# Two attention blocks on one core: how the negated row maxima are added to the scores, four 32-row products at the end of a step in place of two pairs of 64-row products inside it

## The chip, the cores and the metric

The kernel runs on one core of a Trainium2 chip. The metric is the device time of one execution in microseconds (us), lower is better. A core has a matrix engine, TensorE (PE in the profile, its weight loads PEld), a vector engine, VectorE (DVE), a scalar engine, ScalarE (ACT), GpSimd (POOL), and SyncE (SP), which issues the DMAs here.

## What is computed

Two attention blocks, one after the other, over 8 images of 512 channels and 32 x 32 = 1024 positions. Each block is a group norm, projections to q, k and v, 8 heads of attention of width 64 over the 1024 positions, an output projection, and a residual. The first block has a layer norm before the residual. Cut to what matters:

```python
x = _group_norm(hidden_states, gn_gamma, gn_beta)
q = x @ wq.T + bq
k = x @ wk.T + bk
v = x @ wv.T + bv
scores = jnp.einsum('bhid,bhjd->bhij', q * scale, k)
probs = jax.nn.softmax(scores.astype(jnp.float32), axis=-1)
ctx = jnp.einsum('bhij,bhjd->bhid', probs, v)
out = _layer_norm(ctx @ wo.T + bo, ln_gamma, ln_beta)
hout = jnp.einsum('oc,bct->bot', proj_w, hout) + proj_b[:, None]
return out + residual
```

The softmax needs, for each query, the maximum of its scores over all keys, which is subtracted before the exponential. The change is about how that maximum gets into the scores.

## The kernel before

All is float32. The products for projections and scores run in fp32r (one pass of the engine), with each operand split in a high and a low part, so that one product becomes three: high x high, low x high, high x low. The products of the probabilities with v, the output projection and the transposes run in plain fp32.

The body handles one image in one block, and there are 8 + 8 = 16 of them. A body has 8 **units**: a pair of heads (4 pairs) times a half of the queries (512). A unit has 4 **steps** (`STEPS`), and a step takes two key tiles of 128 keys, 2s and 2s + 1. In each step PE issues, in the order that the Python code writes:

- `max_step(i, u + 1, 2 * s)`: a pair of 64-row products (head 0 on rows 0 to 63 of the array, head 1 on rows 64 to 127) of 128 queries and 512 keys, of the **next** unit, into `max_ps`. It exists for the maxima alone. DVE reduces it in `row_max` (L816), 1 of 8 per unit. `max_ps` is single: `max_step` m waits on `max_done` until DVE has reduced product m - 1 (L448).
- `score_step`: for both key tiles `products` (L470), which is three pairs of 64-row products each into two of the four banks of `scores_ps`, and `less_max` (L477), a pair of 64-row products which adds the negated maxima: `one_rows` is one in rows 0 and 64 and zero elsewhere, and `m_rows` holds the maxima of head 0 in row 0 and of head 1 in row 64. The end of each pair raises `s_acc`, on which the exponential on ACT waits (`exp_step`, L659).
- `max_step(i, u + 1, 2 * s + 1)`, the second pair of the next unit.
- in some steps a projection tile of 12 products of 128 rows (L395), then two `value_step` of the step before (L499: fp32, 128 rows by 64 columns), in step 1 the sums of the exponentials (L507), and at the end of a unit `max_rows` (L458), which transposes the maxima of the next unit.

Unit 7 has no next unit in the body and so no `max_step`. The next image's unit 0 is done in the tail of the body, between output tiles (L526) and v tiles (L437).

The maxima travel so: DVE writes the 8 half maxima of a unit, `both_halves` (L822) takes the smaller of the two negated halves into `neg_max` (columns 0 and 64 of 65), PE transposes that in `max_rows` (65 rows out), ACT copies it to `m_rows` (`take_max`, L649), and the first `less_max` of the unit waits on that (`m_done`).

ACT exponentiates both heads of a key tile in one instruction into a ring of four (`e`, `RING`); POOL adds them up (L1005, L1008); `products` of a key tile waits for the exponential two tiles before it (L464), as it writes the same banks.

Each engine takes its instructions in the order of the code; a wait holds up all that is behind it on that engine.

Of the kernel before, what the change touches and what calls it, by code (L numbers as in the profile page):

```python
# [7 lines left out]
ALU = mybir.AluOpType  # L8
ACT = mybir.ActivationFunctionType
AX_X = mybir.AxisListType.X  # L10

P = 128
B, C, T = 8, 512, 1024
HEADS, D = 8, 64
# [7 lines left out]
STEPS = KT // 2  # L22
RING = 4
ADDS = KT - 1
MAXES = 2 * HALF // P
QUERY_TILES = HALF // P
OUT_TILES = 8
# [27 lines left out]
def key_half(u, s):  # L55

    return K_STEPS.index(s) if u % 2 == 0 and u < UNITS - 2 and s in K_STEPS else None
# [26 lines left out]
def attention_blocks(nc, x, out, middle, weights, wv_in, wo_in, columns, rows, constants):  # L84
    with ExitStack() as ctx_:
        def sb(name, shape, dt=F32):
            return ctx_.enter_context(nc.sbuf_tensor(name, shape, dt))
# [14 lines left out]
        one_rows = sb("one_rows", [P, P], F32R)  # L102
        identity, group_mean, ones = consts[:, 0:P], consts[:, P:2 * P], consts[:, 2 * P:2 * P + D]
# [11 lines left out]
        m_rows = sb("m_rows", [P, 2, HALF], F32R)  # L115
# [3 lines left out]
        e = sb("e", [P, RING, 2, HALF])  # L119
        e_sum = sb("e_sum", [P, 2, 2, HALF])  # L120
        inv_sum = sb("inv_sum", [P, 2, HALF])
        neg_max = sb("neg_max", [P, QUERY_TILES, D + 1])
        half_max = sb("half_max", [P, 2, QUERY_TILES, 2])
        heads_out = sb("heads_out", [P, CT, T])
        x_res = sb("x_res", [P, 2, HALF])
# [25 lines left out]
        scores_ps = psum("scores_ps", [P, 4, HALF])  # L151
# [3 lines left out]
        work_ps = psum("work_ps", [P, HALF])  # L155
# [6 lines left out]
        s_acc = count("s_acc", KT * UNITS)  # L162
# [9 lines left out]
        m_done = count("m_done", UNITS)  # L172
# [10 lines left out]
        max_both = count("max_both", UNITS)  # L183
# [29 lines left out]

        block = ctx_.enter_context(nc.Block())
        LOW, TOP = slice(0, D), slice(D, P)
        OWN = (LOW, TOP)

        def columns_of(tile, n=P):
            return slice(tile * n, (tile + 1) * n)
# [152 lines left out]
        def _(pe):  # L372
# [68 lines left out]
            def max_step(i, u, m):  # L441

                half, it = m // QUERY_TILES, m % QUERY_TILES
                if m == 0:
                    pe.wait_ge(q_high_done.sem, q_high_done.at(i, u + 1))
                if it == 0:
                    pe.wait_ge(k_high_done.sem, k_high_done.at(i, 2 * (u // 2) + half + 1))
                pe.wait_ge(max_done.sem, max_done.at(i, MAXES * u + m))  # L448
                for head in range(2):
                    mm = pe.matmul(max_ps[:, head, :], q_high[OWN[head], u % 2, columns_of(it)],  # L450
                                   k_high[OWN[head], u // 2 % 2, columns_of(half, HALF)], start=True, stop=True)
                mm.then_inc(max_acc.sem, 1)

            def max_rows(i, u):
                pe.wait_ge(max_both.sem, max_both.at(i, u + 1))
                fill_work((m_done, m_done.at(i, u + 1)))
                for it in range(QUERY_TILES):
                    mm = pe.transpose(work_ps[0:D + 1, columns_of(it)], neg_max[:, it, :], identity)  # L458
                mm.then_inc(mt_acc.sem, 1)

            def products(i, u, jt):

                ring, pair, keys = u % 2, u // 2 % 2, columns_of(jt)
                pe.wait_ge(exp_done.sem, exp_done.at(i, max(KT * u + jt - 1, 0)))  # L464
                if jt == 0:
                    pe.wait_ge(k_low_done.sem, k_low_done.at(i, 2 * (u // 2) + 2))
                    pe.wait_ge(q_low_done.sem, q_low_done.at(i, u + 1))
                for n, (k_part, q_part) in enumerate(((k_high, q_high), (k_low, q_high), (k_high, q_low))):
                    for head in range(2):
                        pe.matmul(scores_ps[:, 2 * (jt % 2) + head, :], k_part[OWN[head], pair, keys],  # L470
                                  q_part[OWN[head], ring, :], start=n == 0, stop=False)

            def less_max(i, u, jt):
                if jt == 0:
                    pe.wait_ge(m_done.sem, m_done.at(i, u + 1))
                for head in range(2):
                    mm = pe.matmul(scores_ps[:, 2 * (jt % 2) + head, :], one_rows[OWN[head], :],  # L477
                                   m_rows[OWN[head], u % 2, :], start=False, stop=True)
                mm.then_inc(s_acc.sem, 1)

            def score_step(i, u, s):
                first, second = 2 * s, 2 * s + 1
                products(i, u, first)
                if s:
                    less_max(i, u, first)
                products(i, u, second)
                if s == 0:
                    less_max(i, u, first)
                less_max(i, u, second)

            def value_step(i, u, jt):
                pe.wait_ge(exp_done.sem, exp_done.at(i, KT * u + jt + 1))
# [43 lines left out]
            def body(i, layer, following):  # L536

                more = following is not None
                work_user[:] = [(m_done, m_done.at(i, 1))]
                pe.wait_ge(v_done.sem, v_done.at(i, KT))  # L540
                last_out = y_done if layer == 0 else out_done
                pe.wait_ge(last_out.sem, last_out.at(i, 0))
                for u in range(UNITS):
                    last = u == UNITS - 1
                    for s in range(STEPS):
                        if not last:
                            max_step(i, u + 1, 2 * s)
                        score_step(i, u, s)
                        if not last:
                            max_step(i, u + 1, 2 * s + 1)  # L550
                        half = key_half(u, s)
                        if half is not None:
                            k_tile(i, layer, u // 2 + 1, half)
                        if s == Q_STEP and u + 2 < UNITS:
                            q_tile(i, layer, u + 2)
                        if more and (u, s) == MEANS_AT:
                            group_means(i + 1)
                        if more and (u, s) == VARS_AT:
                            group_vars(i + 1)
                        if s:  # L560
                            value_step(i, u, 2 * s - 2)
                            value_step(i, u, 2 * s - 1)
                        elif u:
                            value_step(i, u - 1, KT - 2)
                            value_step(i, u - 1, KT - 1)
                        if s == SUM_STEP and u:
                            sum_step(i, u - 1)
                        if s == STEPS - 1 and not last:
                            max_rows(i, u + 1)
                if more:  # L570
                    k_tile(i + 1, following, 0, 0, first=True)
                value_step(i, UNITS - 1, KT - 2)
                value_step(i, UNITS - 1, KT - 1)
                if more:
                    k_tile(i + 1, following, 0, 1)
                    q_tile(i + 1, following, 0)
                sum_step(i, UNITS - 1)
                if more:
                    q_tile(i + 1, following, 1)
                for n in range(OUT_TILES + 1):  # L580
                    if n < OUT_TILES:
                        out_tile(i, layer, n, more)
                    if more and n in BEHIND:
                        max_step(i + 1, 0, BEHIND[n])
                        v_tile(i + 1, following, BEHIND[n])
                    if layer == 0 and n >= 1:
                        token_turn(i, n - 1)
                if more:
                    max_rows(i + 1, 0)
# [21 lines left out]
        def _(act):  # L611
# [34 lines left out]
            def take_max(i, u):  # L646
                act.wait_ge(mt_acc.sem, mt_acc.at(i, u + 1))
                act.wait_ge(s_acc.sem, s_acc.at(i, max(KT * (u - 1), 0)))
                nc.scalar.activation(m_rows[0:D + 1, u % 2, :], work_ps[0:D + 1, :], ACT.Copy).then_inc(m_done.sem, 1)  # L649

            def exp_step(i, u, jt):
                act.wait_ge(s_acc.sem, s_acc.at(i, KT * u + jt + 1))
# [91 lines left out]
        def _(dve):  # L744
# [74 lines left out]
            def both_halves(i, u):  # L819
                dve.wait_ge(max_done.sem, max_done.at(i, MAXES * (u + 1)))  # L820
                dve.wait_ge(mt_acc.sem, mt_acc.at(i, u))
                nc.vector.tensor_reduce(neg_max[:, :, 0:D + 1:D], half_max[:, :, :, :].rearrange("p a t h -> p t h a"),  # L822
                                        AX_X, ALU.min).then_inc(max_both.sem, 1)

            def invert(i, u, part):
                if part == 0:
# [145 lines left out]
        def _(pool):  # L972
# [5 lines left out]
            nc.gpsimd.memset(minus_half[:, :], -0.5)  # L978
            nc.gpsimd.memset(neg_max[:, :, :], 0.0).then_inc(zeroed, 1)
            pool.wait_ge(zeroed, 3)  # L980
            for row in (0, D):
                op = nc.gpsimd.memset(one_rows[row:row + 1, :].bitcast(F32), 1.0)
            op.then_inc(zeroed, 1)
            pool.wait_ge(zeroed, 4)
# [117 lines left out]
```

## Time and profile before

| what | value |
|---|---|
| runs (3), median (lowest to highest) | 4327.94 us (4326.52 to 4329.61) |
| profiled execution, its own time | 4323.7 us |
| its span | 4321.9 us |
| granted TensorE clock, mean over the span | 0.981 of full speed |
| PE busy | 4152.4 us, 96% of the span |
| DVE, POOL, ACT busy | 59%, 56%, 38% |
| instructions | 60534 |

How to read it: the profile lists one execution. A row of the timeline gives the start, the duration, the engine, the line of the kernel, the output and the inputs by name, the shape, and how many instructions were merged; a bracket at its end gives the idle time of the engine ahead of it, and what ended that. A matmul's listed duration runs past the start of the next one, since they are pipelined: what a pair of products costs is the distance from its start to the start of what follows. Two products with the same start (x2) run side by side on the two halves of the array.

### The profile page before, as it was taken

The page shows a single profiled execution, that of the slowest core. Times are in us where ns is not written, and L with a number is a line of the kernel's source. Part 1 is how long each engine was busy: PE and PEld are TensorE (multiplying, and loading weights), DVE is VectorE, ACT ScalarE, POOL GpSimd, SP SyncE. Part 2 cuts the span into 40 slices and gives each one's busy share as a digit, 9 for nine tenths or more (in the row PEclk, how much of TensorE's full clock was granted, in tenths as well). Part 3 has the DMA queues.
Part 4 walks back from the last instruction along what each step waited for, and adds up shares of the span by engine and source line. Part 5 has one row for each costly group of instructions (what it writes and reads, how often), then busy time and mean ns, then how long its engine had stood idle before and what let it go on. Part 6 is the DMA issues. An engine that isn't in the chain of part 4 may idle for free.

```text
span 4321.9 us, 60534 instructions
## 1 busy us (share of the span) xinstructions
PE 4152.4 (96%) x21312; PEld 2351.6 (54%) x21312; DVE 2568.9 (59%) x3118; ACT 1640.4 (38%) x2069; POOL 2411.4 (56%) x1162
## 2 busy tenths in 40 slices
PE   8999999999999999999899999999999999999999
PEld 5555555555555555555455555555555555555554
DVE  5665666656566565666666556465564655646554
ACT  3434424344244352434434334243341434424243
POOL 3646736457265572755636547374573646736375
PEclk9999999999999999999999999999999999999999
DMA  2011010110100101001110010101001010010101
GB/s 80 20 35 38 18 50 20 32 38 20 50 20 26 44 20 50 20 24 60 32 59 25 30 40 20 49 20 38 31 20 49 20 47 32 10 54 15 49 1 35
DMA packets 108766, 145.48 MB, mean 34 GB/s; under 512 B 6848, under 2 KB 72512, under 8 KB 108224
## 3 DMA queue, kind: packets, MB, share of 16 engines
q1 hardware_dynamic: 108480, 141.51, 10.3%
q8 instruction: 199, 3.26, 0.3%
q14 instruction: 87, 0.71, 0.1%
HBM read 107.93 MB, written 33.55 MB: 33 GB/s over the span
## 4 chain that ended last, share of the span: by engine, by line
PE 89%; DVE 4%; issue 3%; ACT 3%; POOL 1%; DMA 0%; ACTq 0%; DVEq 0%; SPq 0%; POOLq 0%
PE acc_ps L499 21%; PE scores_ps L470 14%; PE work_ps L395 14%; PE scores_ps L526 10%; PE scores_ps L437 9%; PE max_ps L450 8%; PE scores_ps L477 5%; PE scores_ps L395 3%; PE work_ps L507 3%; PE work_ps L458 2%; DVE xn L783 1%; DVE half_max L816 1%; DVE g_dev L764 1%; ACT x_in L629 1%; ACT e L659 1%
## 5 line engine op out<-in xcount | busy, mean ns | idle before, releaser
L1008 POOL TENSOR_TENSOR e_sum<-e_sum,e 128x1024 f32<-128x1024 f32 x768 | 1868.3, 2433 | 440.6 <-ACT e L659 400.3
L816 DVE TENSOR_REDUCE half_max<-max_ps 128x2 f32<-128x1024 f32 x1024 | 1252.9, 1224 | 911.6 <-PE max_ps L450 910.5
L659 ACT ACTIVATE e<-scores_ps 128x1024 f32<-128x1024 f32 x1024 | 997.2, 1022 | 724.6 <-PE scores_ps L477 708.3
L499 PE MATMUL acc_ps<-e,v 128*64 128x512 f32 x4096 | 1017.3, 618 | 0.0
L1005 POOL TENSOR_TENSOR e_sum<-e 128x1024 f32<-128x1024 f32 x128 | 306.9, 2398 | 973.8 <-ACT e L659 973.8
L395 PE MATMUL work_ps<-xn,wqk 128*128 128x512 f32 x2496 | 639.7, 404 | 9.9 <-DVE xn L783 9.9
L450 PE MATMUL max_ps<-k_high,q_high 64*128 64x512 f32 x2048 | 478.9, 463 | 124.5 <-DVE half_max L816 84.7
L395 PEld LDWEIGHTS work_ps<-xn,wqk 128*128 128x128 f32 x2496 | 455.9, 190 | 190.7 <-issue 91.3
L499 PEld LDWEIGHTS acc_ps<-e,v 128*64 128x64 f32 x4096 | 252.6, 138 | 476.0 <-issue 452.6
L450 PEld LDWEIGHTS max_ps<-k_high,q_high 64*128 64x128 f32 x2048 | 195.6, 187 | 540.3 <-issue 303.9
L829 DVE RECIPROCAL inv_sum<-inv_sum 128x128 f32<-128x128 f32 x512 | 450.9, 920 | 59.8 <-ACT inv_sum L671 59.8
L470 PE MATMUL scores_ps<-q_high,k_high 64*128 64x512 f32 x2048 | 414.8, 401 | 0.5 <-ACT e L659 0.5
L470 PE MATMUL scores_ps<-q_low,k_high 64*128 64x512 f32 x2048 | 410.0, 395 | 0.0
L470 PE MATMUL scores_ps<-q_high,k_low 64*128 64x512 f32 x2048 | 408.0, 394 | 0.0
L437 PE MATMUL scores_ps<-wv,xn 128*128 128x512 f32 x1536 | 389.7, 402 | 0.0
L477 PE MATMUL scores_ps<-m_rows,one_rows 64*128 64x512 f32 x2048 | 388.1, 394 | 0.0
L437 PEld LDWEIGHTS scores_ps<-wv,xn 128*128 128x128 f32 x1536 | 278.3, 188 | 87.8 <-issue 29.3
L649 ACT ACTIVATE m_rows<-work_ps 65x512 fp32r<-65x512 f32 x128 | 76.0, 593 | 604.0 <-PE work_ps L458 604.0
L677 ACT ACTIVATE y_out<-work_ps,cols 128x128 f32<-128x128 f32 x256 | 96.2, 455 | 376.0 <-PE work_ps L533 376.0
L1014 POOL TENSOR_TENSOR heads_out<-heads_out,inv_sum 128x512 f32<-128x512 f32 x128 | 180.3, 1409 | 99.8 <-DVE inv_sum L829 99.8
L1020 POOL TENSOR_TENSOR ln_rstd<-ln_var,minus_half 128x1 f32<-128x1 f32 x64 | 38.3, 598 | 352.2 <-DVE ln_var L853 352.2
L470 PEld LDWEIGHTS scores_ps<-q_high,k_high 64*128 64x128 f32 x2048 | 195.3, 186 | 67.3 <-ACT e L659 38.3
(83 smaller groups left out, 3345.5 us busy)
## 6 DMA issues: line engine op xcount, KB each, us to landing
x_in<-middle SPq DMA_DIRECT2D x64, 512.0 KB, 3.4
x_in<-in_x SPq DMA_DIRECT2D x56, 512.0 KB, 3.6
x_res<-in_x SPq DMA_DIRECT2D x64, 256.0 KB, 3.1
middle<-y_out SPq DMA_DIRECT2D x64, 256.0 KB, 2.5
x_res<-middle SPq DMA_DIRECT2D x64, 256.0 KB, 3.2
out<-y_out SPq DMA_DIRECT2D x64, 256.0 KB, 2.0
heads_out<-in_x SPq DMA_DIRECT2D x4, 512.0 KB, 6.1
wo<-in_wo SPq DMA_DIRECT2D x2, 1024.0 KB, 8.0
```

The costliest lines, as they stand in the source:

```text
L395: mm = pe.matmul(dst, wqk[:, pair, which, w_part, columns_of(kt)], xn[:, x_part, kt, columns_of(half, HALF)], start=kt == 0 and n == 0, st ...
L437: mm = pe.matmul(scores_ps[:, 2 * (jt % 2), :], xn[:, x_part, kt, columns_of(jt)], wv[:, w_part, kt, :], start=kt == 0 and n == 0, stop=kt ...
L450: mm = pe.matmul(max_ps[:, head, :], q_high[OWN[head], u % 2, columns_of(it)], k_high[OWN[head], u // 2 % 2, columns_of(half, HALF)], star ...
L470: pe.matmul(scores_ps[:, 2 * (jt % 2) + head, :], k_part[OWN[head], pair, keys], q_part[OWN[head], ring, :], start=n == 0, stop=False)
L477: mm = pe.matmul(scores_ps[:, 2 * (jt % 2) + head, :], one_rows[OWN[head], :], m_rows[OWN[head], u % 2, :], start=False, stop=True)
L499: mm = pe.matmul(acc_ps[OWN[head], :], v[:, jt, at:at + D], e[:, jt % RING, head, :], start=jt == 0, stop=jt == KT - 1)
L526: mm = pe.matmul(scores_ps[:, 1 + 2 * (n % 2), :], lhs, rhs, start=kt == 0, stop=kt == CT - 1)
L659: nc.scalar.activation(e[:, jt % RING, :, :], scores_ps[:, 2 * (jt % 2):2 * (jt % 2) + 2, :], ACT.Exp)\
L816: nc.vector.tensor_reduce(half_max[:, half, it, :], max_ps[:, :, :], AX_X, ALU.max, negate=True)\
L829: nc.vector.reciprocal(place, place).then_inc(inv_done.sem, 1)
L1005: nc.gpsimd.tensor_tensor(total, e[:, 0, :, :], new, ALU.add).then_inc(sum_done.sem, 1)
L1008: nc.gpsimd.tensor_tensor(total, total, new, ALU.add).then_inc(sum_done.sem, 1)
```

## The change

`less_max` moves out of the middle of the block to its end, behind the second `max_step`, and does both key tiles at once: four products of 32 rows, one on each quarter of the array's rows, for head 0 and head 1 and the two key tiles. For that, `m_rows` and `one_rows` now have their rows at 0, 32, 64 and 96: `neg_max` has 97 columns, filled by two reductions on DVE in place of one, the transposes put out 97 rows, and ACT copies 97. `score_step` is gone; its two `products` stand in the body.

```diff
-        neg_max = sb("neg_max", [P, QUERY_TILES, D + 1])
+        neg_max = sb("neg_max", [P, QUERY_TILES, TOP_ROW + 1])
...
+        QUADS = [slice(QUAD * g, QUAD * g + QUAD) for g in range(4)]
...
-                    mm = pe.transpose(work_ps[0:D + 1, columns_of(it)], neg_max[:, it, :], identity)
+                    mm = pe.transpose(work_ps[0:TOP_ROW + 1, columns_of(it)], neg_max[:, it, :], identity)
...
-            def less_max(i, u, jt):
-                if jt == 0:
+            def less_max(i, u, s):
+
+                if s == 0:
                     pe.wait_ge(m_done.sem, m_done.at(i, u + 1))
-                for head in range(2):
-                    mm = pe.matmul(scores_ps[:, 2 * (jt % 2) + head, :], one_rows[OWN[head], :],
-                                   m_rows[OWN[head], u % 2, :], start=False, stop=True)
-                mm.then_inc(s_acc.sem, 1)
-
-            def score_step(i, u, s):
-                first, second = 2 * s, 2 * s + 1
-                products(i, u, first)
-                if s:
-                    less_max(i, u, first)
-                products(i, u, second)
-                if s == 0:
-                    less_max(i, u, first)
-                less_max(i, u, second)
+                for jt in range(2):
+                    for head in range(2):
+                        rows = QUADS[2 * head + jt]
+                        mm = pe.matmul(scores_ps[:, 2 * jt + head, :], one_rows[rows, :], m_rows[rows, u % 2, :],
+                                       start=False, stop=True)
+                    mm.then_inc(s_acc.sem, 1)
...
                         if not last:
                             max_step(i, u + 1, 2 * s)
-                        score_step(i, u, s)
+                        products(i, u, 2 * s)
+                        products(i, u, 2 * s + 1)
                         if not last:
                             max_step(i, u + 1, 2 * s + 1)
+                        less_max(i, u, s)
...
-                nc.scalar.activation(m_rows[0:D + 1, u % 2, :], work_ps[0:D + 1, :], ACT.Copy).then_inc(m_done.sem, 1)
+                nc.scalar.activation(m_rows[0:TOP_ROW + 1, u % 2, :], work_ps[0:TOP_ROW + 1, :], ACT.Copy).then_inc(m_done.sem, 1)
...
-                nc.vector.tensor_reduce(neg_max[:, :, 0:D + 1:D], half_max[:, :, :, :].rearrange("p a t h -> p t h a"),
-                                        AX_X, ALU.min).then_inc(max_both.sem, 1)
+                halves = half_max[:, :, :, :].rearrange("p a t h -> p t h a")
+                nc.vector.tensor_reduce(neg_max[:, :, 0:TOP_ROW:D], halves, AX_X, ALU.min)
+                nc.vector.tensor_reduce(neg_max[:, :, QUAD:TOP_ROW + 1:D], halves, AX_X, ALU.min)\
+                    .then_inc(max_both.sem, 1)
```

How the instructions stand on PE in one step (unit 0, step 1), before. `max_ps` is the product for the next unit's maxima, the rows with `one_rows` are `less_max`; a row without a product is a register instruction.

```order
L450 MATMUL max_ps<-k_high,q_high 128x512 [waits max_done]
L450 MATMUL max_ps<-k_high,q_high 128x512
...
L470 MATMUL scores_ps<-q_low,k_high 128x512 x2
L477 MATMUL scores_ps<-m_rows,one_rows 128x512 x2
L464 REGISTER_ALU
L470 MATMUL scores_ps<-q_high,k_high 128x512 [waits exp_done]
...
L477 MATMUL scores_ps<-m_rows,one_rows 128x512 x2
L448 REGISTER_ALU
L450 MATMUL max_ps<-k_high,q_high 128x512 [waits max_done]
L450 MATMUL max_ps<-k_high,q_high 128x512
L499 MATMUL acc_ps<-e,v 64x512 [waits ctx_raw,v_done,exp_done]
```

The same step on PE with the change (its lines have shifted: L454 is `max_step`, L474 `products`, L484 `less_max`, L496 `value_step`):

```order
L454 MATMUL max_ps<-k_high,q_high 128x512 [waits max_done]
L454 MATMUL max_ps<-k_high,q_high 128x512
...
L474 MATMUL scores_ps<-q_low,k_high 128x512 x2
L468 REGISTER_ALU
L474 MATMUL scores_ps<-q_high,k_high 128x512 [waits exp_done]
...
L474 MATMUL scores_ps<-q_low,k_high 128x512 x2
L452 REGISTER_ALU
L454 MATMUL max_ps<-k_high,q_high 128x512 [waits max_done]
L454 MATMUL max_ps<-k_high,q_high 128x512
L484 MATMUL scores_ps<-m_rows,one_rows 128x512 x4
L496 MATMUL acc_ps<-e,v 64x512 [waits ctx_raw,v_done,exp_done]
```

Between the two `max_step` of a step stand now six pairs of products where eight stood, and all four products with `one_rows` stand behind the second `max_step`, which waits on `max_done`.

## Rows read from the trace of the kernel before

**Rows 1.** The page: busy time of each engine, and the chain by engine.

```profile
PE 4152.4 (96%) x21312; PEld 2351.6 (54%) x21312; DVE 2568.9 (59%) x3118; ACT 1640.4 (38%) x2069; POOL 2411.4 (56%) x1162
PE 89%; DVE 4%; issue 3%; ACT 3%; POOL 1%; DMA 0%; ACTq 0%; DVEq 0%; SPq 0%; POOLq 0%
```

**Rows 2.** Groups by line, whole span: busy us, mean ns of one, idle before.

```profile
L816 DVE TENSOR_REDUCE half_max<-max_ps 128x2 f32<-128x1024 f32 x1024 | 1252.9, 1224 | 911.6 <-PE max_ps L450 910.5
L477 PE MATMUL scores_ps<-m_rows,one_rows 64*128 64x512 f32 x2048 | 388.1, 394 | 0.0
L822 DVE TENSOR_REDUCE neg_max<-half_max 128x8 f32<-128x16 f32 x128 | 22.0, 172 | 4.4
```

**Rows 3.** Timeline of PE in one step (unit 6, step 1): start us, us.

```profile
1039.75 0.50 PE L450 MATMUL max_ps<-k_high,q_high 64*128 64x512 f32 x2
1040.08 0.40 PE L470 MATMUL scores_ps<-q_high,k_high 64*128 64x512 f32 x2
1040.32 0.39 PE L470 MATMUL scores_ps<-q_high,k_low 64*128 64x512 f32 x2
...
1041.47 0.39 PE L470 MATMUL scores_ps<-q_low,k_high 64*128 64x512 f32 x2
1041.70 0.39 PE L477 MATMUL scores_ps<-m_rows,one_rows 64*128 64x512 f32 x2
1041.93 0.40 PE L450 MATMUL max_ps<-k_high,q_high 64*128 64x512 f32 x2
1042.26 1.94 PE L499 MATMUL acc_ps<-e,v 128*64 128x512 f32 x8
```

**Rows 4.** Timeline of DVE, ACT and PEld in the same step.

```profile
1040.29 1.22 DVE L816 TENSOR_REDUCE half_max<-max_ps 128x2 f32<-128x1024 f32 x1 [1.07 <-PE max_ps L450]
1041.30 1.94 ACT L659 ACTIVATE e<-scores_ps 128x1024 f32<-128x1024 f32 x2 [0.83 <-PE scores_ps L477]
1041.70 0.19 PEld L450 LDWEIGHTS max_ps<-k_high,q_high 64*128 64x128 f32 x2
```

**Rows 5.** Timeline, unit 0, step 1: a second max product that waited for DVE.

```profile
69.95 1.21 DVE L816 TENSOR_REDUCE half_max<-max_ps 128x2 f32<-128x1024 f32 x1
71.22 0.50 PE L450 MATMUL max_ps<-k_high,q_high 64*128 64x512 f32 x2 [0.42 <-DVE half_max L816]
71.65 0.65 PE L499 MATMUL acc_ps<-e,v 128*64 128x512 f32 x2
71.77 1.23 DVE L816 TENSOR_REDUCE half_max<-max_ps 128x2 f32<-128x1024 f32 x1 [0.60 <-PE max_ps L450]
```

**Rows 6.** Timeline of PE in a tail: a lone 64-row pair between 128-row products.

```profile
1088.83 0.59 PE L526 MATMUL scores_ps<-wo,heads_out 128*128 128x512 f32 x1
1089.35 0.50 PE L450 MATMUL max_ps<-k_high,q_high 64*128 64x512 f32 x2
1089.78 3.06 PE L437 MATMUL scores_ps<-wv,xn 128*128 128x512 f32 x12
1092.68 0.59 PE L526 MATMUL scores_ps<-wo,heads_out 128*128 128x512 f32 x1
```

**Rows 7.** Timeline of PE: the long wait of a body, in unit 5, step 1.

```profile
1016.67 0.80 PE L450 MATMUL max_ps<-k_high,q_high 64*128 64x512 f32 x2 [4.40 <-DVE half_max L816]
1017.40 1.12 PE L499 MATMUL acc_ps<-e,v 128*64 128x512 f32 x2
```

**Rows 8.** Who waited for whom, PE: us in total, times, longest.

```profile
PE max_ps L450 <- DVE half_max L816: 84.7, 41, 4.5
PE scores_ps L470 <- ACT e L659: 0.5, 1, 0.5
```

**Rows 9.** Timeline of PE in unit 7, whose steps have no max product.

```profile
1068.45 0.41 PE L470 MATMUL scores_ps<-q_low,k_high 64*128 64x512 f32 x2
1068.68 0.41 PE L477 MATMUL scores_ps<-m_rows,one_rows 64*128 64x512 f32 x2
1069.02 0.65 PE L499 MATMUL acc_ps<-e,v 128*64 128x512 f32 x2
```

More of the change, by code:

```diff
@@ L24 @@
 ADDS = KT - 1
+QUAD = P // 4
+TOP_ROW = 3 * QUAD
 MAXES = 2 * HALF // P
@@ L980, in _ @@
             pool.wait_ge(zeroed, 3)
-            for row in (0, D):
+            for row in range(0, P, QUAD):
                 op = nc.gpsimd.memset(one_rows[row:row + 1, :].bitcast(F32), 1.0)
```

## The prediction, made before the changed kernel was run

> **What bounds the kernel now.** First the page: PE is busy for 96% of the span and makes 89% of the chain that ended last [rows 1]. So what counts is each start-to-start distance on PE, and each wait that stands in its queue. Then the groups by line: the products with the negated maxima are 2048, so 512 steps of four [rows 2]. Then one step in time, read by distances between starts. Inside a run of 64-row pairs a pair costs 0.23 us (1040.32 to what follows, or 1041.47 to 1041.70 to 1041.93); the first pair behind 128-row work costs 0.33 (1039.75 to 1040.08), and so does the last pair ahead of such work (1041.93 to 1042.26) [rows 3]. A switch of the array between 64-row and 128-row products thus costs 0.10 at each side. A lone pair between two kinds of 128-row work pays both: 0.43 (1089.35 to 1089.78) [rows 6].
>
> The second thing to see is DVE. It reduces each max product in 1.22 us [rows 2], and `max_ps` is single, so the second max product of a step may not start before the first is reduced. In the step shown the first starts at 1039.75, its reduction at 1040.29 and ends at 1041.51 [rows 4]. The second product starts at 1041.93, and its weight load, which carries the wait, at 1041.70 [rows 3, 4]: the reduction was done only 0.19 ahead of that load. PE waited for this reduction 41 times in the whole run, 84.7 us [rows 8], and not in the ordinary step.
>
> **What the change removes on PE.** Two pairs of 0.23 in each of 512 steps, 0.46 a step. Both stand between the two max products in the 448 steps that have them (28 a body, 16 bodies; unit 7 has none). The order on PE shows it: six pairs between the two max products, where eight stood.
>
> **What it adds on PE.** One group of four 32-row products a step, between 64-row work and 128-row work. No such group is in the trace. Its lower bound is the distance of a pair inside a run, 0.23, if the four go side by side and 32 rows next to 64 are no switch. The nearest row is the lone pair, 0.43 [rows 6]: also one group, with other kinds of product on both sides. If the four go in two turns, it is 0.43 + 0.23 = 0.66, the upper bound. I take 0.43. The Trainium skill (TensorEngine Tiling, Key Properties) says that a change of the tiling mode, not merely of the tile, drains the engine, which speaks against this change. The rows agree for 64 against 128 rows (0.33 and 0.43 against 0.23); no row here shows 32 against 64. By that rule alone the sum below stands as it is; without it the first rival holds. Another page (TensorE: Matmul & The Clock Gate, Part 3, measured speedup) gives 3.07 times for four row tiles in place of 4; worked out from it, an estimate, the four would take 1.3 times one product, 0.07 us a step more, and the time would be near 4446.
>
> **The wait that comes up.** Without the 0.46, the second max product is due at 1041.47 and its weight load at 1041.24. But the reduction ends at 1041.51 still, as its start hangs on the first product alone. So PE now stops, in every ordinary step. What such a stop looks like is in the trace: the reduction ends at 71.16 (69.95 + 1.21), the product starts at 71.22, 0.06 later, and what follows with another shape starts 0.43 after that, at 71.65 [rows 5].
>
> **An ordinary step, summed.** From the first max product to the values: before, 1039.75 to 1042.26, 2.51 [rows 3]. After: 0.54 to the start of the reduction, 1.22 for it, 0.06 to the product, 0.43 to the group of four, 0.43 to the values: 2.68. That is 0.17 more; I take 0.16, as each start is good to 0.01 only and five of them are added here. In words: most of the 0.46 saved is given back to the wait, and the four products cost their 0.43 in the open.
>
> **Steps that are not ordinary.**
> - 41 second max products waited already [rows 8]. There the reduction's end sets the time before and after, nothing is saved ahead of it, and the group of four comes on top. For 15 of them, the long waits of unit 5 (4.40 us), the clock is low after the stop and a stopped pair takes 0.73 (1016.67 to 1017.40) [rows 7], so I take 0.73 for the group: 15 x 0.73 = 11 us. The other 26: 26 x 0.43 = 11 us.
> - Unit 7, 64 steps, no max product: 0.46 removed (the last pair 1068.68 to 1069.02 has the switch in it, which another now pays [rows 9]), 0.43 added: -0.03 x 64 = -2 us.
> - The first step of each body, 16: it starts behind another order of work. I take 0, with bounds of -0.46 to +0.43 each, -7 to +7 us.
> - That leaves 448 - 41 - 16 = 391 ordinary steps: 391 x 0.16 = 63 us.
>
> Sum: 63 + 11 + 11 - 2 = 83 us.
>
> **What I cost at nothing.** The second reduction into `neg_max`: 128 x 0.172 = 22 us on DVE [rows 2], which is busy 59%. It stands behind the last reduction of a unit and ahead of `max_rows`. Behind a stopped product DVE starts 0.55 after it (71.22 to 71.77) [rows 5], reduces for 1.23 and then needs two times 0.17, 2.12 in all. PE has the stopped product (0.43), the group of four (0.43) and the values (1.94) ahead of `max_rows`, 2.80. If that cover were gone, the second reduction would cost its 22 us. The 97 rows out of the transposes instead of 65, and ACT's copy of 97 in place of 65 partitions, change neither the number of columns that are streamed nor the elements per partition. The exponentials: the first of a step's two now starts at the end of the block, some 1.2 later. Two take 1.94 [rows 4]; `products` two tiles on come behind the values (1.94) and a max product (0.33), and the second of them 0.69 (three pairs) later still. From the start of the group of four PE comes to them after 0.43 + 1.94 + 0.33 = 2.70 and 3.39; the exponentials are done about 1.5 and 2.4 after it, if they start 0.5 behind it, as DVE does behind a product. Each has about 1 us to spare. PE waited for one once, 0.5 us, before [rows 8]. Only at the very end of the run, with nothing between the last group and the last values, does it show: about 1 us, once.
>
> The profiled execution took 4323.7 us, its span 4321.9; the runs shown are 4326.5 to 4329.6, so 3 to 6 above it, median 4.2 above. 4323.7 + 83 = 4406.7, and with 4 for the usual run 4411. I give **4410 us**, 1.9% slower. A measurement of this kernel tells about 0.2% (9 us) from no change.
>
> **Rivals.**
> - **No switch between 32 and 64 rows** (faster or the same). The four follow the second max product like one more pair. An ordinary step: 1.82 to the second product, 0.33 for it after its stop, 0.33 for the group with the switch to 128 rows: 2.48 in place of 2.51, -0.03 x 391 = -12. The 41 that waited: 26 x 0.23 + 15 x 0.4 = 12. Unit 7: -0.23 x 64 = -15. Together -15: **4313 us**. It decides where the group of four costs under 0.27 instead of 0.43, since 83 / 512 = 0.16. For it: both are part-array, row-tiled products of fp32r. Against it: every change of shape seen in rows 3, 5 and 6 costs.
> - **The four don't go side by side**, so the change doesn't do what it says: two turns, 0.23 more x 512 = 118, **4528 us**. For it: the trace shows two at a time, never four. Against it: the four write four different banks, from four different row ranges.
> - **Neither switch nor stop** (much faster): if PE's queue let the group of four or the weights go ahead of a waiting max product, or DVE came earlier, the saving would show whole, up to 0.23 x 512 = 118, **4210 us**. Against it: in rows 5 all behind the waiting product waits.
>
> **How the numbers follow.** My forecast gets 0.66: the wait is arithmetic on rows, the price of the group is the nearest row. Its own range, with the group at 0.43 plus or minus 0.07 (36 us) and the first steps plus or minus 7, is 4367 to 4453. The first rival gets 0.18, of which a half is more than 0.2% below 4328 and nearly all the rest within 0.2%; two turns 0.10; neither 0.06, spread from 4210 to 4310. The range, 4306 to 4453, takes in the forecast and nearly all of the first rival and leaves out the other two. Faster 0.09 + 0.06 = 0.15, same 0.08, slower 0.77.
>
> **What the changed profile would show.** PE's waits for the reduction go from 41 to well over 400, with some 0.3 us between the last pair of `products` and the second max product. The group of four starts with one start for all four, 0.43 behind a stopped product, and the values start 0.43 behind it. DVE's groups keep their durations, and `max_rows` waits for nothing new. The forecast is wrong if the second max product doesn't stop, or if the group costs near 0.23 (rival one) or 0.66 (rival two).

## The result, and the profile after

| | before | changed |
|---|---|---|
| median (15 runs each) | 4326.71 us | 4319.55 us |
| lowest to highest | 4323.14 to 4333.78 | 4315.32 to 4321.43 |
| ratio, 95% interval | | 0.9981, 0.9974 to 0.9989 |
| span of the profiled execution | 4321.9 us | 4319.2 us |
| granted TensorE clock, mean | 0.981 | 0.989 |

The change is 7 us faster, which is just within 0.2%. 4410 us was forecast, with a range from 4306 to 4453. The forecast of a clear loss was wrong. That the measured time lies inside the range is luck: the range reaches down to 4306 for the rival "No switch", and the rows below rule that rival out.

The surprise is that the ordinary step does what was forecast. The timeline of PE of the changed kernel in the same place as [rows 3], unit 6, step 1:

```profile
1036.83 0.50 PE L454 MATMUL max_ps<-k_high,q_high 64*128 64x512 f32 x2
1037.17 0.39 PE L474 MATMUL scores_ps<-q_high,k_high 64*128 64x512 f32 x2
...
1038.33 0.39 PE L474 MATMUL scores_ps<-q_low,k_high 64*128 64x512 f32 x2
1038.65 0.50 PE L454 MATMUL max_ps<-k_high,q_high 64*128 64x512 f32 x2
1039.08 0.51 PE L484 MATMUL scores_ps<-m_rows,one_rows 32*128 32x512 f32 x4
1039.52 0.65 PE L496 MATMUL acc_ps<-e,v 128*64 128x512 f32 x2
```

And of DVE and of the weight loads there:

```profile
1037.37 1.22 DVE L815 TENSOR_REDUCE half_max<-max_ps 128x2 f32<-128x1024 f32 x1 [1.50 <-PE max_ps L454]
1038.65 0.19 PEld L454 LDWEIGHTS max_ps<-k_high,q_high 64*128 64x128 f32 x2 [0.36 <-DVE half_max L815]
1039.08 0.19 PEld L484 LDWEIGHTS scores_ps<-m_rows,one_rows 32*128 32x128 f32 x4 [0.24 <-issue]
```

From the first max product to the values it is 1036.83 to 1039.52, 2.69 us, where the forecast had 2.68 and the step before 2.51 [rows 3]. The reduction ends at 1038.59, the second max product's weights load at 1038.65, 0.06 later, as in [rows 5]. The four 32-row products start together (x4) 0.43 behind the stopped product and cost 0.44 themselves: four go at once, and a switch between 64 and 32 rows costs here what one between 64 and 128 costs.

This stop does not show where the prediction looked for it. In the view of who waited for whom, PE's own wait went down; the weight load's count went up, 183 to 435 (a product's listed end runs past the next start, so a gap of 0.1 us on PE is covered in that view). Of before, then of the changed kernel, which answers to [rows 8]:

```profile
PEld max_ps L450 <- DVE half_max L816: 217.8, 183, 4.9
```

```profile
PEld max_ps L454 <- DVE half_max L815: 200.1, 435, 3.6
PE max_ps L454 <- DVE half_max L815: 39.9, 27, 3.2
```

PE's wait fell from 84.7 to 39.9 us although it now stops in every step. So one kind of wait has gone. It is the long one of unit 5, step 1 [rows 7]. In that place DVE computes the group norm's statistics of the next image, and the reduction on which PE waits stands behind them in its queue. DVE there, before:

```profile
1009.17 2.79 DVE L764 TENSOR_SCALAR g_dev<-bn,g_mean 128x4 f32<-128x4 f32 x4
1011.99 1.20 DVE L769 TENSOR_TENSOR g_sq<-g_dev 128x16 f32<-128x16 f32 x1
1013.22 2.26 DVE L771 SCALAR_TENSOR_TENSOR g_exp<-bn,g_sq 128x16 f32<-128x16 f32 x1
1015.41 1.21 DVE L816 TENSOR_REDUCE half_max<-max_ps 128x2 f32<-128x1024 f32 x1
```

and POOL beside it, before:

```profile
1009.54 2.39 POOL L1005 TENSOR_TENSOR e_sum<-e 128x1024 f32<-128x1024 f32 x1 [4.71 <-ACT e L659]
1011.89 1.27 POOL L1014 TENSOR_TENSOR heads_out<-heads_out,inv_sum 128x512 f32<-128x512 f32 x1
1013.12 4.76 POOL L1008 TENSOR_TENSOR e_sum<-e_sum,e 128x1024 f32<-128x1024 f32 x2
```

The same two engines in the changed kernel, DVE first:

```profile
1007.28 0.63 DVE L763 TENSOR_SCALAR g_dev<-bn,g_mean 128x4 f32<-128x4 f32 x4
1007.95 0.17 DVE L768 TENSOR_TENSOR g_sq<-g_dev 128x16 f32<-128x16 f32 x1
1008.15 0.17 DVE L770 SCALAR_TENSOR_TENSOR g_exp<-bn,g_sq 128x16 f32<-128x16 f32 x1
1009.00 1.22 DVE L815 TENSOR_REDUCE half_max<-max_ps 128x2 f32<-128x1024 f32 x1 [0.67 <-PE max_ps L454]
```

```profile
1008.55 2.40 POOL L1006 TENSOR_TENSOR e_sum<-e 128x1024 f32<-128x1024 f32 x1 [4.18 <-ACT e L658]
```

These DVE operations work on 4 to 16 numbers per partition. Where POOL is at work they end, one after the other, when a POOL instruction ends (1011.96, 1013.19, 1015.48 against POOL's 1011.93, 1013.16 and some 1015.5). Where POOL is idle the whole chain takes 1.04 us, 1007.28 to 1008.32. In the changed kernel it is through 0.23 us before POOL starts. Two shifts make this. In the step ahead of this one, the second max product now comes before `less_max`, and with it come its reduction and DVE's chain behind that. And the exponentials, on which POOL waits, now start behind that max product. The chain's start lies 0.37 ahead of POOL's (1009.17 to 1009.54) before, and 1.27 ahead (1007.28 to 1008.55) after.

The stop is not all that goes. Behind it, from the second max product to the next step, PE took 6.03 us before (1016.67 to 1022.70), at a mean granted clock of 0.51: nearly all of it at the lower of the two levels, 1.2 and 2.4 GHz, after PE had stood for 4.40 us. In the step ahead and in the step after it was 1.00. In the changed kernel the granted clock is 1.00 throughout this step, and the same stretch, with the four products in it, takes 3.59.

Where the time went, from the distances between the starts of the first max products of successive steps (and of successive max products in the tails) in the two traces, over the 15 bodies that are followed by another:

| place | forecast for it | measured |
|---|---|---|
| unit 5, step 1, all 15 bodies | +11 us | -106.8 us (12.5 to 5.4 us a step in the mean) |
| ordinary steps, 14 bodies (24 each, 336) | +54 (336 x 0.16) | +58.6 |
| unit 0, step 1, 14 bodies | +6 | +6.1 (5.06 to 5.50 a step) |
| unit 0, step 0, 14 bodies | 0 (-6 to +6) | +1.9 |
| unit 7 and tails, 14 bodies | -2 | +0.7 |
| the body that swaps weights (image 7 of the first block), without unit 5, step 1 | +7 | +27.8 |

The sum is -11.8 us; the first body starts 2.8 us later, and the last takes 6.3 longer, which makes the -2.7 between the spans. The 2.8 are no effect of the change as far as the traces tell: over all nine traces of this document the first body starts between 62.9 and 65.8 us, and in experiment 7, whose PE order is that of the change, at 63.5.

### The profile page after: what moved, and what is told of

It reads as the page before. It is cut to its first block, busy times and chain, and to the rows that moved or that the text cites. A ratio compares the mean times of both kernels' runs of the same rounds, so it can differ in the third digit from the quotient of the medians.

```text
span 4319.2 us, 60664 instructions
## 1 busy us (share of the span) xinstructions
PE 4194.7 (97%) x21312; PEld 2255.7 (52%) x21312; DVE 2477.7 (57%) x3246; ACT 1632.6 (38%) x2069; POOL 2414.0 (56%) x1164
## 4 chain that ended last, share of the span: by engine, by line
PE 95%; DVE 2%; issue 2%; POOL 1%; ACT 1%; DMA 0%; SPq 0%; DVEq 0%; POOLq 0%; ACTq 0%
PE acc_ps L496 22%; PE scores_ps L474 16%; PE work_ps L399 14%; PE scores_ps L523 10%; PE max_ps L454 10%; PE scores_ps L441 9%; PE scores_ps L484 5%; PE scores_ps L399 3%; PE work_ps L504 3%; PE work_ps L462 2%; POOL e_sum L1009 1%; DVE half_max L815 1%; PE work_ps L530 1%; DVE wqk L746 0%; ACT k_high L635 0%
## 5 line engine op out<-in xcount | busy, mean ns | idle before, releaser
L496 PE MATMUL acc_ps<-e,v 128*64 128x512 f32 x4096 | 997.5, 608 | 0.0
L454 PE MATMUL max_ps<-k_high,q_high 64*128 64x512 f32 x2048 | 516.2, 500 | 80.5 <-DVE half_max L815 39.9
L454 PEld LDWEIGHTS max_ps<-k_high,q_high 64*128 64x128 f32 x2048 | 193.8, 186 | 612.5 <-issue 397.0
L496 PEld LDWEIGHTS acc_ps<-e,v 128*64 128x64 f32 x4096 | 249.4, 136 | 434.9 <-issue 433.5
L474 PE MATMUL scores_ps<-q_high,k_high 64*128 64x512 f32 x2048 | 419.2, 405 | 0.5 <-ACT e L658 0.5
L474 PE MATMUL scores_ps<-q_low,k_high 64*128 64x512 f32 x2048 | 410.6, 397 | 0.0
L474 PE MATMUL scores_ps<-q_high,k_low 64*128 64x512 f32 x2048 | 407.9, 394 | 0.0
L648 ACT ACTIVATE m_rows<-work_ps 97x512 fp32r<-97x512 f32 x128 | 76.8, 600 | 589.4 <-PE work_ps L462 589.4
L484 PE MATMUL scores_ps<-m_rows,one_rows 32*128 32x512 f32 x2048 | 262.0, 501 | 0.0
L474 PEld LDWEIGHTS scores_ps<-q_high,k_high 64*128 64x128 f32 x2048 | 195.8, 187 | 75.8 <-ACT e L658 51.2
```

The costliest lines, as they stand in the source:

```text
L484: mm = pe.matmul(scores_ps[:, 2 * jt + head, :], one_rows[rows, :], m_rows[rows, u % 2, :], start=False, stop=True)
L496: mm = pe.matmul(acc_ps[OWN[head], :], v[:, jt, at:at + D], e[:, jt % RING, head, :], start=jt == 0, stop=jt == KT - 1)
```

## The experiments

The theory: the change costs some 0.17 us in each ordinary step, for the stop and the second switch, about 70 us, and pays with a collision of DVE's small operations with POOL's additions that it happens to undo. Rivals: the shorter products or PE's own order bring the gain, or the four are cheap and the stop alone costs. Each run has its own runs of the kernel before beside it, with medians of 4323.6 (first four) and 4325.61 us (last three).

### 1. The kernel before, POOL's addition held back

```diff
                     for jt in range(KT):
+                        if following is not None and (u, jt) == (MEANS_AT[0], 1):
+                            pool.wait_ge(gn_step.sem, gn_step.at(i + 1, 4))
                         sum_step(i, u, jt)
```

> The kernel before, with one wait more: in unit 5 of each body with a next image POOL's first addition waits until the group deviation on DVE is through. Theory (the changed kernel pays some 0.17 us in each ordinary step, and gets it back because its later exponentials keep POOL's additions off DVE's small group-statistics operations, about 7.4 us in each of 15 bodies): the long wait of unit 5, step 1 (12.8 us for the step) falls to about 5.3, 15 x 7.4 = 110 us less, near 4217 us, well below both kernels. Rival (the time came back through the order on PE itself, or through the shorter products): POOL's wait changes nothing, 4327, or costs up to 15 x 1 us.

Measured: 4226.1 us (4224.39 to 4227.58), ratio 0.9773, 0.976 to 0.9787. One wait more on POOL takes 97 us out. DVE and POOL in that place:

```profile
990.26 0.63 DVE L764 TENSOR_SCALAR g_dev<-bn,g_mean 128x4 f32<-128x4 f32 x4
990.92 0.18 DVE L769 TENSOR_TENSOR g_sq<-g_dev 128x16 f32<-128x16 f32 x1
991.13 0.17 DVE L771 SCALAR_TENSOR_TENSOR g_exp<-bn,g_sq 128x16 f32<-128x16 f32 x1
```

```profile
991.54 2.40 POOL L1005 TENSOR_TENSOR e_sum<-e 128x1024 f32<-128x1024 f32 x1 [5.63 <-DVE g_exp L771]
```

`gn_step` reaches 4 when the last operation of DVE's chain is through. The chain is whole at 0.63, 0.18 and 0.17, with POOL's start behind it, and the step takes 5.26 in place of 12.53 us in the mean: 109 us over 15 bodies. As PE's order is the same in both, the two parts of this can be told apart. From the first to the second max product it is 2.19 in place of 6.77, 69 us over 15 bodies: the stop. From there to the next step it is 3.06 in place of 5.76, 40 us: the same products, at a granted clock of 1.00 instead of 0.51 in the body of [rows 7]. Some 8 us are lost again: POOL's later start brings its additions over the second group statistic, where one DVE operation (L779) takes 2.25 us in place of 1.13 (medians) and step 3 of unit 5 takes 8.50 in place of 7.94. The rival falls: PE's order here is that of before, word for word.

### 2. The changed kernel, the chain put back into POOL's additions

```diff
-                        if more and (u, s) == MEANS_AT:
-                            group_means(i + 1)
                         if more and (u, s) == VARS_AT:
                             group_vars(i + 1)
                         if s:
...
                         elif u:
                             value_step(i, u - 1, KT - 2)
                             value_step(i, u - 1, KT - 1)
+                        if more and (u, s) == MEANS_AT:
+                            group_means(i + 1)
```

> The changed kernel, with the product of the group means moved on PE from ahead of the values of unit 5, step 0 to behind them (1.9 us later), so that DVE's group deviation falls into POOL's additions again. Theory: DVE's small operations take 1 to 2.4 us each again, step 1 of unit 5 grows by 5 to 9 us in 15 bodies, 75 to 135 us, near 4420. Rival (the gain comes from elsewhere): at most 15 x 1.9 = 29 us more, 4320 to 4349.

Measured: 4413.63 us (4411.73 to 4413.79), 94 us over the change. The DVE row, and POOL's two rows at the time:

```profile
1026.34 3.56 DVE L763 TENSOR_SCALAR g_dev<-bn,g_mean 128x4 f32<-128x4 f32 x4
```

```profile
1026.00 2.38 POOL L1006 TENSOR_TENSOR e_sum<-e 128x1024 f32<-128x1024 f32 x1 [4.18 <-ACT e L658]
1028.34 1.26 POOL L1015 TENSOR_TENSOR heads_out<-heads_out,inv_sum 128x512 f32<-128x512 f32 x1
```

Four operations that took 0.63 take 3.56, and are through at 1029.90, 0.30 behind the end of both of POOL's (1029.60). Unit 5, step 1 is back at 11.9 us in the mean. This is also what the change costs without its gift: 4413.63 lies within 4 us of the forecast. That closeness is in part luck: in this trace unit 5, step 1 is still 9 us under the kernel before, where +11 was forecast, and the body that swaps weights is 27 over it, where +7 was, and these two misses of 20 cancel.

### 3. The order of the change with two pairs of 64 rows

`m_rows`, `one_rows` and `less_max` as before; only the body's order is that of the change:

```diff
-                        score_step(i, u, s)
+                        products(i, u, 2 * s)
+                        products(i, u, 2 * s + 1)
                         if not last:
                             max_step(i, u + 1, 2 * s + 1)
+                        less_max(i, u, 2 * s)
+                        less_max(i, u, 2 * s + 1)
```

> The order of the change alone: less_max at the end of the block behind the second max product, but as two pairs of 64-row products with the maxima kept in rows 0 and 64. Theory: the stop at the second max product stays, and a step costs 1.82 + 0.33 + 0.23 + 0.33 = 2.71 against 2.68 of the change and 2.51 of before; unit 5's long wait is gone as in the change, since that comes from the order. So 0.03 x 512 = 15 us over the change, 4330 to 4340. Rival one (the four 32-row products are what saves): the time before plus 0.20 x 391 = 78, 4400. Rival two (a switch to 32 rows costs more than the rows show): below the change, under 4315.

Measured: 4319.97 us (4316.8 to 4322.94), the time of the change. PE in an ordinary step:

```profile
1030.52 0.50 PE L450 MATMUL max_ps<-k_high,q_high 64*128 64x512 f32 x2
1030.86 0.63 PE L477 MATMUL scores_ps<-m_rows,one_rows 64*128 64x512 f32 x4
1031.41 1.94 PE L499 MATMUL acc_ps<-e,v 128*64 128x512 f32 x8
```

From the stopped product to the values it is 0.89, two pairs without a switch between; in the change it is 0.87, one group with a switch (1038.65 to 1039.52). So the four side by side gain 0.02 to 0.03 a step over two pairs, and the rest of the change, its loss and its gain, is its order. Unit 5, step 1 is at 5.44 here. The forecast 15 us over the change was too much: ordinary steps cost 6 us more than in the change over 14 bodies, and unit 7 does not differ at all. The total doesn't show even the 6: the first steps of the bodies, the tails and the start of the run came out some 7 us lower in this trace, and they differ by several us between other traces too.

### 4. The four products ahead of the second max product

The changed kernel with POOL's wait of experiment 1, and:

```diff
                         products(i, u, 2 * s + 1)
+                        less_max(i, u, s)
                         if not last:
                             max_step(i, u + 1, 2 * s + 1)
-                        less_max(i, u, s)
```

> The four 32-row products ahead of the second max product, so that this has no stop, with POOL's wait of the first experiment so that unit 5 stays clear. Theory: three switches in place of two, a step is 0.33 + 5 x 0.23 + 0.33 + 0.43 + 0.43 = 2.67, as in the change: 4310 to 4330. Rival (the 0.17 is the stop alone, and the four are cheap): 0.17 x 391 = 66 us below the change, near 4253.

Measured: 4303.95 us (4301.92 to 4305.14). PE in an ordinary step:

```profile
1027.11 0.39 PE L474 MATMUL scores_ps<-q_low,k_high 64*128 64x512 f32 x2
1027.43 0.51 PE L484 MATMUL scores_ps<-m_rows,one_rows 32*128 32x512 f32 x4
1027.87 0.50 PE L454 MATMUL max_ps<-k_high,q_high 64*128 64x512 f32 x2
1028.30 1.94 PE L496 MATMUL acc_ps<-e,v 128*64 128x512 f32 x8
```

Now no max product of an ordinary step stops, and the step costs the same: 0.32, 0.44 and 0.43 for three switches. Over 14 bodies the ordinary steps cost 56.1 us more than before, with the stop 58.6. The rival, that the stop alone costs, falls. It is 6 us below its range for reasons outside the ordinary step: unit 0, step 1, where the reduction was waited for already, is back at 5.07 (6 us), and the swapping body loses 15 us in place of 28; the first steps of the bodies take 8 us more against that.

### 5. The swapping body: weights ahead of the exponentials

In the body that exchanges the weights, ACT rounds a piece (L616 after the change, L617 before) and DVE forms its low part (L746, before L747), twice a unit in the first units. Unit 1, step 2 in the changed kernel, DVE, POOL, ACT and the max products:

```profile
1988.40 2.63 DVE L746 SCALAR_TENSOR_TENSOR wv<-w_raw,wv 128x512 fp32r<-128x512 f32 x1 [2.49 <-ACT wv L616]
1990.95 1.21 DVE L815 TENSOR_REDUCE half_max<-max_ps 128x2 f32<-128x1024 f32 x1
```

```profile
1985.61 4.88 POOL L1009 TENSOR_TENSOR e_sum<-e_sum,e 128x1024 f32<-128x1024 f32 x2 [1.23 <-ACT e L658]
```

```profile
1984.51 1.94 ACT L658 ACTIVATE e<-scores_ps 128x1024 f32<-128x1024 f32 x2 [2.07 <-PE scores_ps L484]
1987.25 0.60 ACT L670 ACTIVATE inv_sum<-work_ps 128x512 f32<-128x512 f32 x1 [0.81 <-PE work_ps L504]
1987.74 0.62 ACT L616 ACTIVATE wv<-w_raw 128x512 fp32r<-128x512 f32 x1
```

```profile
1987.13 0.50 PE L454 MATMUL max_ps<-k_high,q_high 64*128 64x512 f32 x2
1992.22 0.49 PE L454 MATMUL max_ps<-k_high,q_high 64*128 64x512 f32 x2 [3.19 <-DVE half_max L815]
```

The same step before, where the first max product starts at 2002.07:

```profile
2003.34 1.52 DVE L747 SCALAR_TENSOR_TENSOR wv<-w_raw,wv 128x512 fp32r<-128x512 f32 x1 [2.06 <-ACT wv L617]
1999.41 4.90 POOL L1008 TENSOR_TENSOR e_sum<-e_sum,e 128x1024 f32<-128x1024 f32 x2 [1.45 <-ACT e L659]
2002.68 0.62 ACT L617 ACTIVATE wv<-w_raw 128x512 fp32r<-128x512 f32 x1
2006.05 0.49 PE L450 MATMUL max_ps<-k_high,q_high 64*128 64x512 f32 x2 [1.62 <-DVE half_max L816]
```

ACT comes to the weights behind `inv_sum`, which waits for PE's row sums, and does so 0.61 us behind the first max product in both kernels. DVE, which idles for it, starts 1.27 behind that product in both. What differs is POOL: its additions end 3.36 behind that product in the change (1990.49) and 2.24 before (2004.31), as the exponentials now come later. DVE's operation ends 0.54 behind POOL's addition in the change, 0.55 before, and PE, with two pairs fewer ahead, is at the second max product 0.46 sooner, so it waits 3.19 in place of 1.62. Behind the longer wait the granted clock is low too: from the stopped product to the next step, mean 0.61 over 4.37 us, where it was 1.00 over 2.29 before. The edit, in ACT's body, on the changed kernel:

```diff
+                        if swap and (u, s) in SWAP_AT:
+                            split_w(1, SWAP_AT.index((u, s)), w_raw[:, :])
                         exp_step(i, u, 2 * s)
                         exp_step(i, u, 2 * s + 1)
...
-                        if swap and (u, s) in SWAP_AT:
-                            split_w(1, SWAP_AT.index((u, s)), w_raw[:, :])
```

> The changed kernel, with ACT's rounding of the second block's weights moved ahead of the two exponentials of its step (it happens in the one body that swaps weights, image 7 of the first block). Theory: the 28 us that this body loses outside unit 5 come from ACT's rounding standing behind exponentials that now start later, so that DVE's half of it falls into POOL's additions and the next max product waits; moved ahead, 15 to 28 us come back, 4292 to 4305. Rival (they come from POOL alone, whatever ACT's order): within 5 us of the change.

Measured: 4287.85 us (4286.63 to 4288.85), 32 us below the change. For the q and k pieces DVE's operation still takes 1.93 us in the mean (1.91 in the change), and for the four v pieces 2.60 (1.66), so the collision with POOL is still there. What has gone is DVE's wait for ACT ahead of it, 20.4 us in all for the eight q and k pieces and 9.3 for the v pieces, of which none is left: DVE now stands in POOL's additions while it would have idled. In the step shown its operation ends 1.42 behind the first max product in place of 3.90, and PE waits 0.71. So an earlier start cures this without a change on POOL, and the rival, which said that ACT's order does not matter, falls. My theory falls in one part: the rows above show that the later exponentials delayed POOL's additions and not ACT's rounding. An edit to POOL alone in this place was not run. The size was 4 us past my range.

### 6. The kernel before with both edits

> The kernel before with POOL's wait of the first experiment and with the weights' rounding ahead of the exponentials. Theory: the swapping body had some 18 us of such waits before too (its steps 2 of units 1 to 6 take 1 to 3.5 us longer than in other bodies); part of it goes, 5 to 18 us below the first experiment, 4208 to 4221. Rival: no change from it, 4226.

Measured: 4208.84 us (4204.76 to 4210.68), ratio 0.973, 0.9717 to 0.9744. It is the fastest of all, 117 us below the kernel before and 111 below the change, with the 64-row products where they were. The weights' edit alone is worth 17 us here, near the upper end of what was expected: the swapping body lost time in this way before the change too.

### 7. The changed kernel with POOL's wait: the control

> The changed kernel with POOL's wait of the first experiment. Theory: POOL's first addition starts only after the group deviation there anyway, so nothing changes: within 8 us of the change, 4312 to 4328. Rival (POOL's wait gains something else in the first experiment, which the change would gain too): toward 4210.

Measured: 4319.87 us (4317.29 to 4320.99). The wait that takes 97 us out of the kernel before does nothing to the change, which has its gain already.

## Why the prediction was wrong

**What held.** The bound: PE's distances between starts. The price of the group of four, 0.43 forecast and 0.44 measured, with the switch to 32 rows; so "No switch" and "The four don't go side by side" are both out. The stop: the reduction's chain of 0.54, 1.22 and 0.06 sets the second max product. The ordinary step, 2.68 against 2.69, and its total, 54 against 58.6 us over 14 bodies. The max products of unit 0, step 1, which waited already: 0.43 forecast, 0.44 measured. What I costed at nothing (the second reduction into `neg_max`, the wider transposes) stayed near nothing: DVE's second reduction takes 0.16 us and PE's wait ahead of the transposes stayed at 13.5 us, behind the same releaser. Only the transposes themselves grew, with 97 rows from 0.58 to 0.61 us, 4 us over all 128. One sentence of the working does not fit its own sum: the wait does not take back most of the 0.46. The second max product starts 2.18 behind the first before and 1.82 in the change, so 0.36 is kept there and 0.10 given back; what eats the rest is the group's 0.43 and the second switch, 0.10.

**What failed.** The step is "There the reduction's end sets the time before and after", with 15 x 0.73 = +11 us for the long waits of unit 5. It took the 4.40 us wait [rows 7] as given, with the low clock behind it, and asked what the change adds behind it, not what made the reduction late. What made it late was to be read in the groups by line of the kernel before:

```profile
L764 DVE TENSOR_SCALAR g_dev<-bn,g_mean 128x4 f32<-128x4 f32 x64 | 43.5, 748 | 0.6
L771 DVE SCALAR_TENSOR_TENSOR g_exp<-bn,g_sq 128x16 f32<-128x16 f32 x16 | 32.1, 2003 | 0.6
```

Means of 748 and 2003 ns for 4 and 16 numbers per partition, where the shortest of them took 221 and 174 ns, and where the reduction of 16 numbers into `neg_max` takes 172 [rows 2]. The rest of their time is waiting for POOL, as experiment 1 shows. The change moves DVE's chain 0.9 us ahead relative to POOL's first addition, and the term comes out as -107, 118 us off. The sign "DVE's groups keep their durations" failed with it: L764's mean fell to 225 ns, L771's to 176. Experiments 1 and 2 show the cause from both sides: the kernel before without the collision at 4226, the change with it at 4414.

The Trainium skill (SBUF — State Buffer, SBUF: two separate sides) says that VectorE and GpSimd share one pair of ports as an exclusive lock, held for a whole instruction, while the loser blocks. The trace agrees in its pattern: the small operations end with POOL's instructions (1011.96 against 1011.93, 1013.19 against 1013.16). Read against the page of before, this rule would have given a rival of its own, since the change moves exponentials, and with them POOL's additions.

**What was mis-sized.** The swapping body: +7 forecast, +27.8 measured. The later exponentials were costed at nothing, with PE's own waits on them as the only check. But POOL's additions follow them, and in this body they come to lie 1.1 us further over DVE's part of the weights (3.36 against 2.24 us behind the first max product), so PE waits longer and the granted clock falls behind the wait. It is the collision of unit 5 with the other sign. The rows of experiment 5 show it; no run isolates it. The -2 us for unit 7 came out as +0.7 with the tails; the cause was not tried.

**The sign.** The two errors of -118 and +21 outweigh the +83: the changes meant for the score block nearly cancel against a shift of two engines that the change does not name. That they cancel so closely is chance: experiment 2 moves the product of the group means alone and is 94 us slower.

## What to carry to other kernels

A change of order on one engine moves every engine that follows it. List, for each result that comes earlier or later, what its reader does next, and what that engine shares with others. When a wait is long, find what made the releaser late before taking it as fixed: here the operations whose mean was several times their shortest were themselves waiting, and curing that was worth far more than the edit in hand (97 us for one added wait, against 7 for the change). Count a long stop with what follows it: 40 of the 109 us of unit 5 were the low granted clock behind the stop. And a group that goes into another row shape costs 0.43 to 0.44 us here, with 64 rows or with 32: two pairs in the running shape cost 0.46, so packing four into one group has next to nothing to win.

## What the runs showed of the hardware that I had not expected

- DVE operations on 128 x 4 and 128 x 16 numbers, 0.17 to 0.23 us alone, took 1.1 to 2.4 us beside POOL's additions, whereas the reductions from the matrix engine's output kept 1.21 to 1.23 us in all these places.
- Four 32-row products start together and cost what a lone 64-row pair costs, 0.44 against 0.43 us, switches included.
- After PE had stood for 4.40 us the granted clock was at its lower level, and the products behind the stop took 6.03 us; with PE's order unchanged and no stop they take 3.06.
- An idle stretch of some 0.1 us between products is not in PE's list of waits at all; the weight load's list has it.
